# Expert routing of a transformer kernel: weights' bounds and low halves made elsewhere, one-hot work shared anew

### Which function is being tuned?

```python
gates = softmax(x @ Wg + bg); _, top_idx = top_k(gates, 2)      # 8 experts
g = gates * one_hot(top_idx).sum(-2); g = g / sum(abs(g))
h = gelu(einsum('btd,edh->bteh', x, W1) + b1)                   # 128 -> 512
eo = einsum('bteh,ehd->bted', h, W2) + b2                       # 512 -> 128
return einsum('bte,bted->btd', g, eo)
```

### Which lines change?

What it does, by parts:

- The weights' bounds: instead of DVE's two maxima over 128 x 4096, ACT takes the root of the sum of squares of each row of raw1 and raw2 (`act_bounds`: two Square activations that also sum, then one Sqrt), after its share of the front. The table load for Exp (the `warm` activation) moves behind it in layer 0.
- `dve_peaks` and `pe_peaks` move behind the running sums (L604, and the matmuls L682 and L683).
- The weights' halves: ACT writes the high half of a chunk straight from the raw weights (one `mul` instead of two instructions). PE makes the low half in PSUM: a float32 matmul of the raw chunk with a diagonal matrix of the scale (`spread_scale`) and a float16 matmul of the high half with minus identity (`less16`) onto it (`pe_low`). ACT copies the sum out to float16. The PSUM tile is `ps_y`, two banks, in turn. POOL's part is gone. PE has 4 of the 16 chunks ahead of its one-hot loop and one after each n = 3, 7, ..., 47 (at the head of that step).
- The shares of the one-hot loop: in layer 0 ACT makes `hot_low` only for n of (49, 52, 54, 57, 60, 62), in layer 1 for the 24 with n % 8 in (1, 4, 6). DVE makes the other 58 and 40. POOL's share stays. The rings have 16 slots.
- The small tables, b1T and the scales stay on the chip between the layers. Layer 1 no longer loads them: ten fewer transfers ahead of the weights' 16 on its SP queue. Layer 0 stores two fewer.

```diff
@@ Preparation @@
-    def pool_lows(self, pool): ...
-    def dve_most1(self, dve): ...
-    def dve_most2(self, dve): ...
+    def act_bounds(self, act):
+        s, w = self.nc.scalar, self.w
+        act.wait_ge(self.w1_loaded, 16)
+        s.activation(w.w1[:].rearrange("p e n h -> p (e n h)")[:, 0:w.E * w.H], self.raw1[:].rearrange("p e h -> p (e h)"),
+                     ACT.Square, accum_out=self.most[:, 0:1]).then_inc(self.squared, 1)
+        act.wait_ge(self.w2_loaded, 16 * w.E)
+        s.activation(w.w2[:].rearrange("p e n c d -> p (e n c d)")[:, 0:w.E * w.H], self.raw2[:].rearrange("p e c d -> p (e c d)"),
+                     ACT.Square, accum_out=self.most[:, 1:2]).then_inc(self.squared, 1)
+        act.wait_ge(self.squared, 2)
+        s.activation(self.most[:, 0:2], self.most[:, 0:2], ACT.Sqrt).then_inc(self.most_ready, 2)
-    def act_scale(self, act): ...
+    def act_halves(self, act, ps):
+        s, sc = self.nc.scalar, self.w.scales
+        act.wait_ge(self.scales_ready, 1)
+        for k in range(2):
+            s.mul(self.spread_scale[:, k, :], self.core.ident[:], sc[:, 3 + k:4 + k]).then_inc(self.spread_scale_ready, 1)
+        for i in range(2 * self.w.E + 2):
+            if i < 2 * self.w.E:
+                k, raw, high, low = self.chunk(i)
+                s.mul(high, raw, sc[:, 3 + k:4 + k]).then_inc(self.high_ready, 1)
+            if i >= 2:
+                act.wait_ge(self.low_made, i - 1)
+                s.copy(self.chunk(i - 2)[3], ps[:, i % 2, :]).then_inc(self.low_ready, 1)
+    def pe_low(self, pe, i, ps):
+        t = self.nc.tensor
+        k, raw, high, low = self.chunk(i)
+        pe.wait_ge(self.less_ready, 1)
+        pe.wait_ge(self.spread_scale_ready, k + 1)
+        pe.wait_ge(self.high_ready, i + 1)
+        if i >= 2:
+            pe.wait_ge(self.low_ready, i - 1)
+        t.matmul(ps[:, i % 2, :], self.spread_scale[:, k, :], raw, start=True, stop=False)
+        t.matmul(ps[:, i % 2, :], self.less16[:], high, start=False, stop=True).then_inc(self.low_made, 1)
@@ moe_ffn @@
-    HOT = 8
-    by_act = [n for n in range(2 * TILES) if n % 2]
+    HOT = 16
+    by_act = [n for n in range(2 * TILES) if n % 8 in (1, 4, 6) and (layer or n > 48)]
@@ pool @@
-                    if prep:
-                        prep.pool_lows(pool)
@@ sync @@
-                        w.load_small(sp)
                         w.load(sp)
@@ vector @@
-                        if prep and g == 2:
-                            prep.dve_most1(dve)
-                        if prep and g == 5:
-                            prep.dve_most2(dve)
...
                     v.tensor_tensor(gap[:, 0], best[:, 1], best[:, 0], ALU.subtract).then_inc(gap_ready, 1)
-                    if prep:
-                        prep.dve_peaks(dve, link)
...
                     link(v.tensor_tensor(run, runs[:, 1, FRONT:], flat(both[:]), ALU.subtract))
+                    if prep:
+                        prep.dve_peaks(dve, link)
                     dve.wait_ge(counted, 1)
@@ tensor @@
-                    if prep:
-                        prep.pe_peaks(pe)
                     pe.wait_ge(last_ready, 1)
...
+                    if prep:
+                        prep.pe_peaks(pe)
+                        pe.wait_ge(yT_ready, GROUPS)
+                        for i in range(4):
+                            prep.pe_low(pe, i, ps_y)
                     for n in range(2 * TILES):
+                        if prep and n % 4 == 3 and n < 48:
+                            prep.pe_low(pe, 4 + n // 4, ps_y)
@@ scalar @@
                     if prep:
                         prep.act_bias(act)
+                        prep.act_less(act)
+                    else:
+                        s.activation(core.warm[:], core.minus_half[:, 0:1], ACT.Exp).then_inc(core.passed, 1)
...
+                    if prep:
+                        prep.act_bounds(act)
+                        s.activation(core.warm[:], core.minus_half[:, 0:1], ACT.Exp).then_inc(core.passed, 1)
                     act.wait_ge(gap_ready, 1)
                     s.activation(gap[:, 1], gap[:, 0], ACT.Exp).then_inc(exp_ready, 1)
                     if prep:
-                        prep.act_scale(act)
+                        prep.act_halves(act, ps_y)
```

More of the change, by code:

```diff
@@ L185, in __init__ @@
         self.fetched = [core.sem(f"fetched{i}") for i in range(GRING)]
-        self.kept = (nc.dram_tensor("kept_w1", (P, E, 2, H), F16), nc.dram_tensor("kept_w2", (P, E, 2, Experts.HC, D), F16),
-                     nc.dram_tensor("kept_b1T", (P, E * Experts.HC), F32), nc.dram_tensor("kept_scales", (P, 8), F32))
+        E, HC = Experts.E, Experts.HC
+        self.small = [core.ctx.enter_context(nc.sbuf_tensor(f"experts_{name}", shape, dt)) for name, shape, dt in (
+            ("b1T", [P, E * HC], F32), ("b2", [P, E, D], F32), ("wg", [P, E], F32), ("bg", [P, E], F32), ("order", [P, E], F32),
+            ("tri", [P, 2, P], F16), ("iota", [P, P], F16), ("iota_e", [P, 2, WORDS * 8], F32), ("token", [P, TILES], F32),
+            ("scales", [P, 8], F32))]
+        self.small_loaded = core.sem("small_loaded")
+        self.kept = (nc.dram_tensor("kept_w1", (P, E, 2, H), F16), nc.dram_tensor("kept_w2", (P, E, 2, HC, D), F16))
 class Experts:
@@ L208, in __init__ @@
         self.w2 = sb("w2", [P, self.E, 2, self.HC, D], F16)
[L209 to L219, removed]
+        self.small = shared.small
+        self.b1T, self.b2_all, self.wg, self.bg_all, self.order, self.tri, self.iota, self.iota_e, self.token, self.scales = self.small
+        self.small_loaded = shared.small_loaded
         self.saved = core.sem(f"experts_saved{self.layer}")
@@ L223 @@
     SMALL = 16 * 8
-    KEPT = 18
+    KEPT = 16
     def load_small(self, sp):
@@ L234, in part @@
     def part(self, n):
[L236 to L239, removed]
+        w1, w2 = (x.ap() for x in self.kept)
+        e = n // 2
         return (w1[:, e], self.w1[:, e]) if n % 2 == 0 else (w2[:, e], self.w2[:, e])
@@ L320, in __init__ @@
         self.ones = sb("ones", [P, P])
+        self.less16 = sb("less16", [P, P], F16)
+        self.spread_scale = sb("spread_scale", [P, 2, P])
+        self.less_ready, self.spread_scale_ready, self.low_made = sem("less_ready"), sem("spread_scale_ready"), sem("low_made")
         self.ps = ctx.enter_context(nc.psum_tensor("prep_ps", [P, 512], F32))
@@ L326, in __init__ @@
         self.diag_ready, self.spread, self.scales_ready = sem("diag_ready"), sem("spread"), sem("scales_ready")
-        self.scaled, self.high_ready, self.low_ready = sem("scaled"), sem("high_ready"), sem("low_ready")
+        self.squared, self.high_ready, self.low_ready = sem("squared"), sem("high_ready"), sem("low_ready")
     def load(self, sp):
@@ L342, in pool_ones @@
         g_.memset(self.ones[:], 1.0).then_inc(self.ones_ready, 1)
[L344 to L351, removed]
     def pe_bias(self, pe):
@@ L399, in dve_peaks, with chunk @@
         v.tensor_tensor(sc[:, 7:8], sc[:, 1:2], sc[:, 2:3], ALU.mult).then_inc(self.scales_ready, 1)
-    def act_scale(self, act):
-        s, w, sc = self.nc.scalar, self.w, self.w.scales
-        act.wait_ge(self.scales_ready, 1)
[L404 to L410, removed]
+    def chunk(self, i):
+        w, e = self.w, i // 2
+        if i % 2 == 0:
+            return 0, self.raw1[:, e], w.w1[:, e, 0, :], w.w1[:, e, 1, :]
+        return 1, self.raw2[:, e].rearrange("p c d -> p (c d)"), w.w2[:, e, 0].rearrange("p c d -> p (c d)"), w.w2[:, e, 1].rearrange("p c d -> p (c d)")
@@ new lines, in act_less @@
+    def act_less(self, act):
+        act.wait_ge(self.core.ident_loaded, 16)
+        self.nc.scalar.mul(self.less16[:], self.core.ident[:], -1.0).then_inc(self.less_ready, 1)
+    def act_halves(self, act, ps):
+        s, sc = self.nc.scalar, self.w.scales
+        act.wait_ge(self.scales_ready, 1)
+        for k in range(2):
[7 more added lines that the diff above has]
+                s.copy(self.chunk(i - 2)[3], ps[:, i % 2, :]).then_inc(self.low_ready, 1)
```

9 lines of the change are left out of this document (removed).

### What did one profiled run look like?

The page is one execution under the profiler, slowest core; times in us unless marked ns, Lnnn a source line. Parts: engine busy times, 40 slices in busy tenths (PEclk is TensorE's granted clock), DMA queues, the critical chain, the costliest instruction groups (busy, mean ns, idle before and its releaser), DMA issues. The chain is left out here.

```text
span 1481.4 us, 32973 instructions
## 1 busy us (share of the span) xinstructions
PE 1144.0 (77%) x11344; PEld 732.7 (49%) x11344; DVE 1138.1 (77%) x2551; ACT 816.1 (55%) x1538; POOL 660.5 (45%) x857
## 2 busy tenths in 40 slices
PE   4159993598988879888546996348988898998894
PEld 4139981355545445554435996344443444443333
DVE  7959983788887897899585997567868877877643
ACT  3578872645335325411246885017877676778881
POOL 0566634564674674356026664542432431421100
PEclk9999995698889989999557998557999999999996
DMA  9005451000000000000421333000000000000000
GB/s 274 15 25 169 127 75 32 22 9 1 22 10 2 17 14 2 2 2 1 141 73 52 90 93 57 24 14 5 12 23 1 16 22 8 15 9 8 2 15 8
DMA packets 57444, 55.84 MB, mean 38 GB/s; under 512 B 11354, under 2 KB 46084, under 8 KB 57284
## 3 DMA queue, kind: packets, MB, share of 16 engines
q1 hardware_dynamic: 48196, 35.10, 7.7%
q0 software_dynamic: 9088, 18.63, 5.7%
HBM read 32.97 MB, written 20.73 MB: 36 GB/s over the span
## 5 line engine op out<-in xcount | busy, mean ns | idle before, releaser
L2120 ACT ACTIVATE l_probs<-l_ps 128x1024 f32<-128x1024 f32 (+1 forms) x320 | 288.0, 946 | 106.1 <-PE l_ps L2006 104.1
L764 POOL DMA_INDIRECT ffn_yg<-y_rows,ffn_index x156 | 156.1, 1000 | 75.7 <-PE ffn_ps_t L779 38.9
L2025 PE MATMUL l_ps<-l_probs,l_vs 128*32 128x512 f32 (+3 forms) x1536 | 165.1, 519 | 29.2 <-DVE l_oTs L2353 16.4
L847 ACT ACTIVATE ffn_hT<-ffn_ps_h,experts_b1T,experts_scales 128x256 f32<-128x256 f32 x312 | 151.1, 563 | 25.9 <-PE ffn_ps_h L794 24.9
L267 POOL DMA_INDIRECT combine_og<-o_rows,combine_place x128 | 140.0, 1094 | 53.7 <-issue 31.7
L1290 PE MATMUL ssm_ps<-ssm_X,ssm_near 32*32 32x256 f32 x2048 | 137.2, 419 | 1.6 <-DVE ssm_Y L1733 1.6
L2344 DVE TENSOR_TENSOR l_probs<-l_probs,last_tri 128x256 f32<-128x256 f32 x256 | 102.0, 437 | 39.2 <-ACT l_probs L2120 37.7
L2006 PE MATMUL l_ps<-l_qkT 32*128 32x512 f16 (+3 forms) x768 | 110.1, 338 | 17.7 <-ACT l_probs L2120 15.6
L872 DVE SCALAR_TENSOR_TENSOR ffn_h<-ffn_hT,experts_scales,ffn_h 128x512 f16<-128x512 f32 x156 | 117.2, 752 | 5.5
L810 PE MATMUL ffn_ps_o<-experts_w,ffn_h 128*128 x624 | 112.0, 219 | 2.0 <-DVE ffn_h L872 2.0
L1532 POOL TENSOR_TENSOR ssm_u_out<-ssm_ysum,ssm_zx 128x256 f32<-128x256 f32 x32 | 69.0, 2157 | 98.6 <-DVE ssm_ysum L1744 98.5
(11 more groups left out here) (344 smaller groups left out, 2932.0 us busy)
## 6 DMA issues: line engine op xcount, KB each, us to landing
o_rows<-ffn_out_sb SPq DMA_DIRECT2D x78, 128.0 KB
y_rows<-ffn_y SPq DMA_DIRECT2D x8, 512.0 KB, 3.7
kept_w<-experts_w SPq DMA_DIRECT2D x16, 256.0 KB
experts_w<-kept_w SPq DMA_DIRECT2D x16, 256.0 KB, 5.8
ffn_yg<-y_rows,ffn_index POOLq DMA_INDIRECT x156
x_res<-in_L_attn_x SPq DMA_DIRECT2D x4, 512.0 KB, 6.1
prep_raw<-in_L_ffn_W SPq DMA_DIRECT2D x1, 2048.0 KB, 10.7
prep_raw<-in_L_ffn_W SPq DMA_DIRECT2D x8, 256.0 KB, 6.5
```

The costliest lines, as they stand in the source:

```text
L764: g_.indirect_dma_start(yg[:, i % RING, j].rearrange("p n d -> p (n d)"), None, w.y_rows.ap(), bass.IndirectOffsetOnAxis(ap=index[:, n:n + ...
L847: s.activation(hT[:, i % 2, c, :], ps_h[:, i % 2, c, :], ACT.Gelu, bias=w.b1T[:, bass.ds(e * HC + c, 1)], scale=SC[:, 6:7]).then_inc(h_rea ...
L2025: ins = t_.matmul(ps_o[VP * h:VP * h + VP, q0 % H:q0 % H + width], vs[:, s % 2, kb, h, :], probs[:, n % PSLOTS, i, at:at + width], start=( ...
L2120: s_.activation(probs[:, w % PSLOTS, i:i + n, 0:width], ps_s[w % 2][:, i:i + n, 0:width], ACT.Exp, scale=SCALE / (UNIT * UNIT)).then_inc(S ...
```

### How fast was the old version?

| | us |
|---|---|
| median of 3 runs (1485.85 to 1488.17) | 1486.47 |
| the profiled execution, its time | 1483.24 |
| its span in the trace | 1481.4 |
| busy PE / DVE / ACT / POOL in the span | 1144.0 / 1138.1 / 816.1 / 660.5 |
| routing of layer 0, first normalized row to index | 14.8 to 91.6 |
| routing of layer 1, likewise | 724.3 to 784.8 |

### What happened to the run time?

New time over old: 0.9865, so faster.

The kernel after takes **1466.49 us** (median, 1461.71 to 1469.61), the kernel before 1486.16 us in the same series: a ratio of 0.9865, 95% interval 0.9838 to 0.9893, or 19.7 us saved. Forecast were 1466.8 and 19.7. The profiled execution of the kernel after took 1469.61 us, with a span of 1467.7.

A forecast was written before the change was run, and what follows sets the result against it. In the two routing stages one engine at a time sets the pace: DVE in front, picks and tables, ACT in the one-hot loop. Savings 13.4 + 3.1 + 3.2 = 19.7 us, taken from the median, gave 1466.8; range 1461 to 1477.

The forecast's parts named there:

- Front of layer 0: Layer 0 up to the first pick: without DVE's two maxima the picks begin at 36.37 us, 4.92 earlier.
- Rival 4: Layer 0's front: ACT's bounds come late, 1.7 us less saved, total 1468.5; chance counted within the forecast's 0.79.
- Sums, peaks, scales: Layer 0 after the picks: running sums at 45.10 us, PE's turning some 0.4, peaks 2.31, scales ready at 47.8.
- Tables: Layer 0's tables take 6.61 us as in layer 1, ending at 54.4 against 71.02, 16.6 earlier.
- Chunks and clock: Layer 0's halves on PE: first chunk at 49.0, 2.14 us each, then 1.04 after 5.3 us; one-hot loop from 55.9.
- Rival 1: Layer 0's chunks and loop: PE stays at 1.2 GHz, index 2.1 us later than before, total 1482.3; chance 0.10.
- The loop of layer 0: Layer 0's one-hot loop: 23.8 us against 20.6, index begun at 78.2 instead of 91.6, 13.4 saved.
- A group of one chunk and four one-hot products: PE's step in layer 0's loop: 1.45 us, bounds 1.39 to 1.89; 12 groups take 17.4 us, n = 47 at 73.3.
- The tail from 71.85: End of layer 0's loop: ACT copies its last chunk, then makes six one-hots PE waits for; 4.9 us to the index.
- Layer 1: Layer 1's routing: front 3.1 us shorter without waiting for small tables, one-hot loop 17.3 us paced by DVE, 3.2 saved.
- a change in the length of the stages after the routing: Sign of being wrong: stages after the routing, which the change doesn't touch, change their own length; no size given.
- the granted clock at 1.00 by 55: Sign expected in the profile after, layer 0: PE's granted clock reads 1.00 by 55 us.

The follow-up runs named there:

- Experiment 3: The kernel before with POOL's 16 subtractions left out and the weights' low halves set to zero, ACT's scaling kept; 1481.61 us, ratio 0.9982.
- experiment 9: The kernel after with no high one-hots on POOL in layer 1, DVE making all 64 of them; 1468.67 us, ratio 0.9881.
- the second profile: The kernel after, unchanged, timed and profiled once more in a later series; 1466.01 us, ratio 0.9853.
- experiment 8: The kernel after with all 16 chunks on PE ahead of its one-hot loop in layer 0; 1478.59 us, ratio 0.9930.

### Why was the prediction right?

**Front of layer 0.** The picks begin at 36.36 (forecast 36.37). Each Square of 4096 columns took 3.62 and 3.60 us, forecast 3.55 from a slope over two shorter rows, and each left a reading of the accumulator of 0.19 that the forecast didn't have. The root was there at 41.0, long before PE asked at 44.88. Rival 4 did not occur.

**Sums, peaks, scales.** The peaks began at 45.36 and the tables at 47.68, forecast 45.1 + 0.4 and 47.8.

**Tables.** They ended at 54.23, forecast 54.4. Experiment 3 shows the reason: POOL's subtractions. Five rows of the kernel before, beside the subtractions, tell which instructions of DVE they slow:

```profile
56.02 1.08 DVE L609 TENSOR_SCALAR ffn_ends<-ffn_count 128x8 f32<-128x8 f32 x1
...
60.47 1.40 DVE L615 TENSOR_TENSOR ffn_owner_le<-ffn_ends,experts_iota_e 128x320 f32<-128x320 f32 x1
61.91 0.49 DVE L617 TENSOR_REDUCE ffn_owner_f<-ffn_owner_le 128x40 f32<-128x320 f32 x1
...
63.21 0.82 DVE L620 CAST ffn_owner<-ffn_words_f 128x5 int32<-128x5 f32 x1
...
66.55 1.26 DVE L626 TENSOR_TENSOR ffn_slot_at<-ffn_slot_at,ffn_mine 128x256 f32<-128x256 f32 x1
```

After, the same five take 0.17, 0.49, 0.49, 0.17 and 0.42:

```profile
48.08 0.17 DVE L618 TENSOR_SCALAR ffn_ends<-ffn_count 128x8 f32<-128x8 f32 x1
...
48.89 0.49 DVE L624 TENSOR_TENSOR ffn_owner_le<-ffn_ends,experts_iota_e 128x320 f32<-128x320 f32 x1
49.42 0.49 DVE L626 TENSOR_REDUCE ffn_owner_f<-ffn_owner_le 128x40 f32<-128x320 f32 x1
...
50.40 0.17 DVE L629 CAST ffn_owner<-ffn_words_f 128x5 int32<-128x5 f32 x1
...
51.54 0.42 DVE L635 TENSOR_TENSOR ffn_slot_at<-ffn_slot_at,ffn_mine 128x256 f32<-128x256 f32 x1
```

Those with two tensors as inputs were slowed, and so were scalar operations and casts with a single input: 8 columns took 0.78 to 1.08 us at L608, L609 and L603 (another cast) where they take 0.17 after. The reductions were not slowed, nor were the instructions that read `ffn_ps_c`, a tile in PSUM (0.17 and 0.16 at L607 and L623, in both kernels). One scalar operation of 8 columns, L621, was spared with 0.16, and no row tells why.

The Trainium skill (SBUF — State Buffer, "Who interferes with whom") says that a DVE instruction with two inputs in SBUF contends with a GpSimd instruction that reads SBUF and that a reduction never does, and these rows agree. It also says that the fast forms of scalar operations and casts block GpSimd wholly, and are blocked by it. The slowed rows with one input agree with that as well. The one-hots don't: they are scalar operations of DVE in float16 beside POOL's, and experiment 9 shows 0.9 us for 83 of them. Either they don't run in such a form, or POOL's subtractions hold DVE up in a way that its one-hots don't; no run here tells which.

**Chunks and clock.** The first chunk began at 49.25 (forecast 49.0) and chunks stepped by 2.26 and 2.14 us, later by 1.08 in a row (forecast 2.14 and 1.04). The trace's own record of the clock begins at 54.76, with a step to 1.00, where the forecast had 54.3. PE's loop began at 56.35, in the second profile at 55.61, forecast 55.9. Rival 1 (the clock stays at 1.2 GHz) is refuted by the rows from 55.27 on.

**The loop of layer 0: the one mis-sized term.** A group of one chunk and four one-hot products was put at 1.45 us, with bounds of 1.39 and 1.89. It took 1.295, so that 12 groups took 1.9 us less. The lower bound came from 0.09 us for a weight load of a one-hot product in a loop in which PE stood still half of the time; the measured group lies below that bound. Between chunks the four took 1.295 - 1.08 = 0.22, 0.054 each. A duration from an engine that waits is no lower bound for the same engine in a stream. The tail from 71.85 was 4.8 us, forecast 4.9. The index came at 76.62 where 78.2 was forecast; 15.0 us saved in place of 13.4.

**Layer 1.** The front took 4.94 us to the first logits (forecast 4.93), 3.1 saved. The loop took 16.99 (forecast 17.3), 3.55 saved in place of 3.2; DVE's step was 0.200 instead of 0.205.

**The sum.** The routing gave 21.6 us and not 19.7. That the median moved by exactly 19.7 is luck of about 2 us: the group's overestimate of 1.9 was made up by as much that the routing gained and the time didn't show, and the second series gave 21.3. Subtracting from the median and not from the profiled execution's own time was right, and the table shows why: a single execution lies several microseconds off in stages that don't change. The forecast also named a change in the length of the stages after the routing as a sign of being wrong. The first profile showed 7.9 us of it and the second 2.9 (1332.2 against 1329.3), about as much as the kernel before shows against itself (6.9).

### What carries over to other kernels?

When work moves off an engine, follow the engine that will be last next, before counting the gain. Experiment 3 freed DVE 12 us earlier and kept 4, because ACT was still tied up. A neighbour on POOL (here subtractions of 1.15 us each) can make DVE's elementwise instructions, those with two tensors and some with one, three to six times as long; look for instructions whose duration doesn't fit their columns. And where a long stream and many short products share PE, interleave them so that the ring of the short ones never fills: the order alone was worth 7 us here, the ring's size nothing.

### What was not expected of the hardware?

The granted clock that the rows print for layer 0's front doesn't tell PE's speed. It reads 1.00 for 49.20 to 51.50 and for 55.20 to 56.30 alike, while two records of 512 columns took 2.04 us in the first and 1.02 in the second:

```profile
49.20:51.50 2.30, 2.25 (x3) 0.99 (x4) 2.06 (x9) 1.13 (x2) 0.00 (x0) 1.00 0.00 0
...
55.20:56.30 1.10, 1.10 (x5) 0.43 (x4) 1.10 (x8) 0.82 (x2) 1.10 (x3) 1.00 0.00 0
```

The second layer's front reads 0.50, and its PE is busy for the same time with the same 96 products (20.07 against 20.06). The cause is a record that begins late: in the kernel after its first entry is a stretch at 1.00 that starts at 54.76 us, in the kernel before one that starts at 106.5 (222 us, as said ahead of its rows, is where that one ends), and the rows print 1.00 for all that lies before it. So the level there has to be read from durations. The forecast named "the granted clock at 1.00 by 55" as a sign to watch, and in the rows that sign would have shown nothing.

The place of the rise moved a little between executions: in the kernel after the third chunk is still partly slow (1.62 us, from 53.65 to 55.27), with all chunks first (experiment 8) the third is fast from 53.56 on. The first entries of the record say the same: 54.76 and 53.53, and between 53.26 and 55.56 in the eight kernels built on the kernel after.
